# Half of the second expert layer in split fp32r products, with the splitting on Pool and VectorE

## The edit

The first half (hidden values 0 to 127) of the second layer's product is computed with high and low parts, as the first layer already is; the second half stays in fp32. The weights' parts are made by Pool in 4 pieces, the high part of the activations by Pool after `weigh(n)`, the low part by VectorE, in its queue after `weigh(n+1)`. The buffers of the activations' parts take the place of `slots`, which the attention has done with by then.

```diff
+PAIRS = 4
+W2_PIECES = 4
...
+            def split_second(k):
+
+                if k == 0:
+                    pool.wait_ge(s_raw2, 16)
+                n = EXPERTS // W2_PIECES
+                mine = slice(k * n, k * n + n)
+                raw = w2[:, k * n * HID:(k + 1) * n * HID].rearrange("p (e a d) -> p e a d", e=n, a=2)[:, :, 0, :]
+                pool.tensor_copy(w2_hi[:, mine, :], raw).then_inc(s_w2split, 1)
+                pool.wait_ge(s_w2split, 2 * k + 1)
+                pool.tensor_tensor(w2_lo[:, mine, :], raw, w2_hi[:, mine, :].bitcast(F32), ALU.subtract)\
+                    .then_inc(s_w2split, 1)
+
+            def high(n):
+
+                p = n % PAIRS
+                pool.wait_ge(s_weighed, n + 1)
+                if n == 0:
+                    pool.wait_ge(s_tr, 4 * B)
+                wait(pool, s_down, n - PAIRS + 1)
+                pool.tensor_copy(act_hi[p][:, :], act_f[n % ACTS][:, 0, :]).then_inc(s_high, 1)
...
+            for k in range(W2_PIECES):
+                split_second(k)
             for i in range(1, B):
                 if i + 1 < B:
                     rotate(i + 1)
...
+            high(0)
             gate_power(1)
+            for n in range(1, UNITS):
+                high(n)
...
+            def low(n):
+
+                p = n % PAIRS
+                dve.wait_ge(s_high, n + 1)
+                V.tensor_tensor(act_lo[p][:, :], act_f[n % ACTS][:, 0, :], act_hi[p][:, :].bitcast(F32), ALU.subtract)\
+                    .then_inc(s_low, 1)
+
...
             weigh(1)
+            low(0)
             gate_var(1)
             gate_rstd(1)
             gate_norm(1)
             weigh(2)
+            low(1)
             gate_low(1)
             weigh(3)
+            low(2)
             router(1, range(R_EXP))
             weigh(4)
+            low(3)
             router(1, range(R_EXP, R_DIFF))
             weigh(5)
+            low(4)
             router(1, range(R_DIFF, R_END))
             for n in range(6, UNITS):
                 weigh(n)
+                low(n - 1)
                 if n == EXPERTS + 2:
                     finish(0)
+            low(UNITS - 1)
             finish(1)
...
-                for half in range(2):
-                    cols = slice(e * HID + half * D, e * HID + half * D + D)
-                    last = mm(bank(DOWN[c], D, CH), w2[:, cols], act_f[n % ACTS][:, half, :], start=False,
-                              stop=e == EXPERTS - 1 and half == 1)
-                last.then_inc(s_down, 1)
+                mm(bank(DOWN[c], D, CH), w2[:, e * HID + D:e * HID + 2 * D], act_f[n % ACTS][:, 1, :],
+                   start=False, stop=False)
+                pe.wait_ge(s_low, n + 1)
+                if n == 0:
+                    pe.wait_ge(s_w2split, 2 * W2_PIECES)
+                three(bank(DOWN[c], D, CH), w2_hi[:, e, :], w2_lo[:, e, :], act_hi[n % PAIRS][:, :],
+                      act_lo[n % PAIRS][:, :], first=False, last=e == EXPERTS - 1).then_inc(s_down, 1)
```

More of the change, by code:

```diff
@@ L106, in build @@
         w2 = sb("w2", [D, EXPERTS * HID])
+        w2_hi = sb("w2_hi", [D, EXPERTS, D], F32R)
+        w2_lo = sb("w2_lo", [D, EXPERTS, D], F32R)
         gw1_hi = sb("gw1_hi", [D, 64], F32R)
@@ L126, in build @@
         rwork = sb("rwork", [TILE, 3, 2 * B])
-        slots = [sb(f"slots{i}", [TILE, 2, 2, HEADS, SLOT], F32R) for i in range(2)]
         v_ones = [sb(f"v_ones{b}", [TILE, 2, HEADS, 32]) for b in range(B)]
@@ L130, in build @@
         xl = sb("xl", [D, N_TOK], F32R)
+        with ExitStack() as slot_mem:
+            slots = [sb(f"slots{i}", [TILE, 2, 2, HEADS, SLOT], F32R, slot_mem) for i in range(2)]
+        act_hi = [sb(f"act_hi{i}", [D, CH], F32R) for i in range(PAIRS)]
+        act_lo = [sb(f"act_lo{i}", [D, CH], F32R) for i in range(PAIRS)]
+        sb("slot_rest", [D, 64])
         rt = [sb(f"rt{i}", [TILE, CT, EXPERTS]) for i in range(6)]
@@ L212, in build @@
          s_ct, s_ct_out, s_bc, s_up, s_gelu, s_down, s_weighed, s_total, s_out0, s_out1, s_wsplit,
-         s_gsplit, s_picked, s_be2, s_cell, s_blank) = (sem(n) for n in (
+         s_gsplit, s_picked, s_be2, s_cell, s_blank, s_w2split, s_high, s_low) = (sem(n) for n in (
             "s_conv_in s_pack s_token s_masks s_ffn_in s_pick s_raw1 s_raw2 s_pool_c s_idle s_rowsum s_wide s_prepared s_prep s_fold s_fold_hi "
@@ L219, in build @@
             "s_ct s_ct_out s_bc s_up s_gelu s_down s_weighed s_total s_out0 s_out1 s_wsplit "
-            "s_gsplit s_picked s_be2 s_cell s_blank").split())
+            "s_gsplit s_picked s_be2 s_cell s_blank s_w2split s_high s_low").split())
         s_frames = [sem(f"s_frames{k}") for k in range(len(FRAME_PARTS))]
```

## The computation

```python
h = tok(x)                                  # 5-tap convolution, relu, batch norm over all tokens
h = h + attention(layernorm(h))             # causal, 8 heads
xf = layernorm(h)
# top 2 of 8 experts per token; all 8 experts are computed and weighted with combine (0 for the others)
out = 0
for e in range(8):
    a = gelu(xf @ we1[e] + be1[e])          # 128 -> 256
    y = a @ we2[e] + be2[e]                 # 256 -> 128
    out = out + combine[:, e:e + 1] * y
h = h + out
```

## The kernel as it stood

| | before |
|---|---|
| median of 3 runs | 174.58 us (174.41 to 175.88) |
| profiled execution, its time | 175.37 us |
| profiled execution, its span | 173.7 us (cores 170.3 to 173.7) |
| TensorE busy | 162.7 us, 94% |
| VectorE / ScalarE / Pool busy | 95.2 / 78.2 / 36.9 us |
| from 115 us to 160 us: TensorE / VectorE / Pool busy | 45.00 / 22.62 / 1.01 us of 45 |
| from 160 us to 174 us: TensorE / VectorE / Pool busy | 10.39 / 6.20 / 0.00 us of 14 |
| granted clock from 115 us on | 1.00 |

### One profiled run, no edit

One profiled execution on the slowest core, in us unless ns is written; L12 is line 12 of the kernel. 1 busy time (PEld: TensorE's weight loads), 2 busy tenths in 40 slices (PEclk: granted clock), 3 DMA queues, 4 the chain that ended last, 5 costly groups with the idle time before them and its releaser, 6 DMA issues.

```text
span 173.7 us, 2328 instructions; the slowest of 8 cores (170.3 to 173.7 us)
## 1 busy us (share of the span) xinstructions
PE 162.7 (94%) x825; PEld 100.2 (58%) x825; DVE 95.2 (55%) x229; ACT 78.2 (45%) x136; POOL 36.9 (21%) x84
## 2 busy tenths in 40 slices
PE   6469999989999999999999979999999999999992
PEld 1123446457756767757756636878766666666440
DVE  3033668638789477674645252763463793236551
ACT  3113866414365123554612576777456834443000
POOL 8044004636336010530420464000100000000000
PEclk9999999699999999999999999999999999999999
DMA  5999997000000000000000000000000000001001
GB/s 110 203 226 246 243 267 290 0 4 4 0 0 2 4 2 0 0 6 0 0 2 4 2 0 0 6 0 0 0 0 4 0 0 0 0 0 59 0 4 59
DMA packets 2484, 7.58 MB, mean 44 GB/s; under 512 B 437, under 2 KB 1473, under 8 KB 2217
## 3 DMA queue, kind: packets, MB, share of 16 engines
q1 hardware_dynamic: 2185, 6.86, 15.1%
q10 hardware_dynamic: 288, 0.57, 1.3%
HBM read 6.88 MB, written 0.52 MB: 43 GB/s over the span
## 4 chain that ended last, share of the span: by engine, by line
PE 86%; DMA 6%; ACT 2%; DVE 2%; issue 1%; POOL 1%; SPq 0%; DVEq 0%; POOLq 0%; ACTq 0%
PE ps L1213 16%; PE ps L991 12%; PE ps L1002 9%; PE ps L966 7%; PE ps L968 6%; PE ps L967 6%; DMA frames<-in_frames_dram 6%; PE ps L1044 4%; PE ps L1068 3%; PE ps L1061 3%; PE ps L1114 2%; PE ps L1070 2%; PE ps L1196 2%; PE ps L1091 2%; PE ps L1063 2%; PE ps L1086 1%
## 5 line engine op out<-in xcount | busy, mean ns | idle before, releaser
L991 PE MATMUL ps<-idle 128*128 128x512 bf16 x97 | 28.4, 414 | 1.3 <-DVE idle L622 1.3
L1213 PE MATMUL ps<-act_f,w 128*128 128x504 f32 x64 | 29.5, 586 | 0.0
L924 DVE TENSOR_TENSOR act_f<-act_f,ps 128x1008 f32<-128x1008 f32 x16 | 19.2, 1203 | 18.3 <-PE ps L1196 16.0
L579 ACT ACTIVATE act_f<-ps,ffn_pack 128x504 f32<-128x504 f32 x32 | 21.0, 681 | 16.4 <-PE ps L968 16.1
L1002 PE MATMUL ps<-frames,conv_in 120*128 120x504 f32 x32 | 19.1, 752 | 4.0 <-DMA frames<-in_frames_dram 3.5
L744 DVE TENSOR_REDUCE neg_max<-ps 126x2 f32<-126x504 f32 (+1 forms) x24 | 16.1, 679 | 8.2 <-PE ps L1070 4.9
L1213 PEld LDWEIGHTS ps<-act_f,w 128*128 128x128 f32 x64 | 12.0, 189 | 9.9 <-issue 8.9
L991 PEld LDWEIGHTS ps<-idle 128*128 128x128 bf16 x97 | 9.8, 112 | 11.2 <-issue 4.4
L966 PE MATMUL ps<-xh,w_hi 128*128 128x504 f32 x32 | 16.2, 508 | 0.0
L475 ACT ACTIVATE p<-ps 126x504 f32<-126x504 f32 x24 | 13.3, 587 | 6.0 <-PE ps L1086 4.6
L1002 PEld LDWEIGHTS ps<-frames,conv_in 120*128 120x128 f32 x32 | 7.0, 237 | 15.5 <-DMA frames<-in_frames_dram 9.1
(11 more groups left out here) (218 smaller groups left out, 256.7 us busy)
## 6 DMA issues: line engine op xcount, KB each, us to landing
frames<-in_frames_dram SPq DMA_DIRECT2D x4, 708.8 KB, 17.0
w_raw<-in_we_dram SPq DMA_DIRECT2D x1, 1024.0 KB, 20.6
w<-in_we_dram SPq DMA_DIRECT2D x1, 1024.0 KB, 22.3
pack<-in_pack_dram ACTq DMA_DIRECT2D x1, 493.0 KB, 9.0
frames<-in_frames_dram SPq DMA_DIRECT2D x2, 236.2 KB, 5.4
frames<-in_frames_dram SPq DMA_DIRECT2D x1, 472.5 KB, 10.3
out_dram<-total SPq DMA_DIRECT2D x1, 252.0 KB, 2.1
out_dram<-total SPq DMA_DIRECT2D x2, 126.0 KB, 1.8
```

Source lines behind the costliest of these rows:

```text
L579: act.activation(act_f[p][:, half, :], bank(UP + 2 * (n % 2) + half, D, CH), ACT.Gelu, bias=be1[:, 2 * e + half:2 * e + half + 1]).then_in ...
L924: V.tensor_tensor(act_f[p][:, :, :], act_f[p][:, :, :], share, ALU.mult).then_inc(s_weighed, 1)
L991: mm(bank(k, 128, 512), idle[:, 0:128], idle[:, :], start=True, stop=True)
L1213: last = mm(bank(DOWN[c], D, CH), w2[:, cols], act_f[n % ACTS][:, half, :], start=False, stop=e == EXPERTS - 1 and half == 1)
```

## A guess before measuring

TensorE was taken to bound the kernel where the change acts; waits of 12.1, 0.65 and about 2.5 us, less 0.17 in unit 15, were summed to plus 15 us: 189.8 us, range 186 to 194.5.

## Timing with the edit

Change in run time: +10.7%.

| | before | after |
|---|---|---|
| median | 175.23 us (174.41 to 176.09, 4 runs) | 194.19 us (193.45 to 195.22, 4 runs) |
| ratio | 1 | 1.107, 95% interval 1.1015 to 1.1126 |
| span of the cores in the profiled execution | 170.3 to 173.7 us | 188.9 to 191.4 us |
| granted clock, mean of a core | 0.98 to 1.00 | 0.964 to 0.990 |

What follows compares the result with a forecast made beforehand.

Steps and rivals of the forecast that it cites:

- the new wait: Second expert layer: weigh(n+1) and low(n) stand between spread(n+1) and the three products; plus 1.1 us per middle or last unit.
- three fp32r products cost less than an fp32 half: Second layer on TensorE: three products cost 0.68 us against 0.845 for an fp32 half, removing 0.165 us per unit.
- forecast 2.6 us: Second layer, 16 units: what the cheaper arithmetic removes taken alone; if nothing waits, 172.0 us; faster by over 1% had 3%.
- Pool's rounding comes a period ahead and costs nothing: Pool, high part of the activations: its rounding comes an entire period ahead and adds nothing.
- Pool's four splits of the weights cost nothing: Pool, second layer's weights: the four splits fall into an idle stretch of Pool and add nothing.
- The terms of the sum: Units 3 to 7 and 9 to 14 12.1 us, unit 8 0.65, units 0 to 2 about 2.5, unit 15 gains 0.17.
- The three products behind a wait: Second layer on TensorE: three fp32r products at 0.23 us each, 0.68 us of a 3.0 us last unit.
- The other parts of a period: Last units: spread 0.23 us, then 2.1 from its end through weigh and subtraction back to TensorE.
- unit 8: Second layer, unit 8: pays 0.65 us of wait, as the bias products fill a part.
- units 0 to 2: First units, where the normalisation of chunk 1 lies in VectorE's queue too: about 2.5 us added.
- a worse case: TensorE: a fallen clock through the new gaps; no size or chance of its own was given.

## Afterwards

### Why the prediction was right, and where its sum was short

The prediction was slower, 189.8 us with a range of 186 to 194.5; measured were 194.19 us, 0.3 us inside the upper end. Its main step was right, the new wait. In VectorE's queue `weigh(n+1)` (the multiplication of the next unit's activations with their routing weight) stands ahead of `low(n)` (the subtraction that makes the low part). `weigh(n+1)` needs `spread(n+1)`, a product of TensorE that brings the routing weight, and TensorE issues that only after `down(n-1)`, the second layer of the unit before. So each set of three products stands behind a spread, a weigh of 1.2 us and a subtraction of 0.68 us; before, the weigh ran beside the second layer and there was no subtraction. That is the main cause of the slowdown. With the three products reading the parts of the unit before, all work kept, the kernel took 173.70 us; with the arithmetic of before, the splitting and the wait kept, it took 194.72 us; with `low(n)` put ahead of `weigh(n+1)` for the later units, nothing else changed, 184.19 us.

The step "three fp32r products cost less than an fp32 half", 0.68 us against 0.845, was right: a period of the last units is 1.76 us without the waits and was 1.92. Of the forecast 2.6 us, 1.6 to 1.8 were measured: without the waits the kernel took 173.70 us, or 173.51 us with unit 0 alone split, against 175.29 before, a ratio of 0.988 in both (intervals from 0.983 to 0.993). The traces show where the rest went. Unit 0 still waits 0.23 us for its part in both kernels, and from its second layer to unit 1's it took 3.62 us, not 3.29; with all units split there is a wait of 0.3 us in one more. The Trainium skill, "FP8 and Floating Point Precision", section "TensorE Precision Notes", says that true fp32 takes 4 passes through the array. The trace comes near that: an fp32 product of 504 columns costs 0.845 us, 3.7 times the 0.23 of an fp32r one.

The step "Pool's rounding comes a period ahead and costs nothing" held: splitting unit 0 alone instead of all 16 units took 173.51 us, 0.2 us from the kernel that splits all of them with nobody waiting. That Pool's four splits of the weights cost nothing was not tested by a run of its own; in the traces the second layer of unit 0 starts at 120.1 to 122.8 us, and before the change at 120.0 to 123.4.

The size was 4.4 us short. 0.65 us of it is the base: the forecast was added to 174.58 us, the median of three runs, and the runs that it is compared with have 175.23. (The terms of the sum make 15.1 us, so 189.7 and not 189.8.) The rest lies in two terms:

- The three products behind a wait were priced at 0.68 us, the distance that back-to-back products have. After standing still, the first took 0.34 us to the next start instead of 0.23, so the three took 0.79 (173.10 to 173.89 us). The other parts of a period were as forecast: 2.13 us from the end of the spread to the products against 2.1. So a period grew by 1.22 us (3.14 against 1.92 in the last units, 4.51 against 3.29 in the middle) and not by 1.1. Over eleven units that is 1.3 us; unit 8 grew by 0.8 instead of 0.65, and units 0 to 2 by 2.9 instead of 2.5 on a core that kept its clock. From unit 0's second layer to the end such a core needs 67.2 us, and before it was 50.3: 16.9 us where 15.1 were forecast.
- The clock was left out of the sum and named only as a worse case, and it came true. After the 1.9 us wait in unit 1, six of eight cores fell to the lower level, and products there were 0.42 us apart. With seven idle products in that wait alone the kernel took 192.64 us, 1.55 us less, and in its profiled execution no core fell.

16.9 and 1.5 make 18.4 of the 19.0 us. The remaining 0.6 was not separated; it is less than the start of unit 0's second layer varies by from core to core (120.1 to 122.8 us).

### What to carry to other kernels

A subtraction of 0.7 us on an engine that is half idle is not free if the bounding engine waits for its result: what counts is what stands ahead of it in its queue, and whether that in turn waits for the bounding engine. Before adding a product to a software pipeline, write down the ring of one period across all queues. A place directly behind its producer took 10 us off here and still left the kernel 4.9% slower than before, since the last units then took 2.51 us each, bound by VectorE and Pool, and not 1.92. A period more of distance took all of it off, but that kernel read the parts of another unit; one that runs the second layer a unit later on its own data was not run. At best the change had 2.6 us of 175 to gain.

A stand of TensorE that the trace gives as 1.1 us made the period 1.22 us longer, although its arithmetic was 0.165 us cheaper, and the longest stand, 1.9 us, also cost the clock for what followed on most cores.

### What the runs showed of the hardware

- Pool's rounding of 128x504 took 0.61 us alone and 1.00 us when it was issued 0.15 us behind VectorE's subtraction with both inputs in SBUF (175.66 and 175.51 us); the subtraction took 0.68 us either way. So Pool paid it all, 0.39 us. The Trainium skill, "SBUF — State Buffer", section "Who interferes with whom", says that a VectorE instruction with two SBUF inputs contends with a GpSimd (Pool) instruction that reads SBUF, and that whichever comes second is blocked until the first is done. The trace agrees on who pays; the 0.39 us are less than the 0.53 us that were left of the subtraction.
- A stand of 1.9 us on TensorE in unit 1 was followed by the lower clock on six of eight cores. In the kernel with `low(n)` ahead of `weigh(n+1)` from unit 5 on, unit 1 has the same stand, and five of eight cores had a granted clock of 0.90 from 119 us to 136 us. The other cores kept theirs. The waits of 1.1 us in the later periods did not do that: in the changed kernel the granted clock was 1.00 on all eight cores from 136 us to 184 us. With an fp32 product behind the wait instead of three fp32r products, and a stand of 1.75 us, it fell on none of eight cores; why was not tested.
